# An adaLN block with gated linear attention and routed experts: another order for the first modulation products and the first step's projections

**Trace summary.** One profiled execution on the slowest core, in us unless ns is written; L12 is line 12 of the kernel. 1 busy time (PEld: TensorE's weight loads), 2 busy tenths in 40 slices (PEclk: granted clock), 3 DMA queues, 4 the chain that ended last, 5 costly groups with the idle time before them and its releaser, 6 DMA issues.

```text
span 575.9 us, 12962 instructions
## 1 busy us (share of the span) xinstructions
PE 455.9 (79%) x2720; PEld 364.4 (63%) x2721; DVE 388.9 (68%) x1398; ACT 297.8 (52%) x951; POOL 328.8 (57%) x331
## 2 busy tenths in 40 slices
PE   4889998968996899533108899999989899999940
PEld 3467667655764676521107788987868788788930
DVE  3437789868987898774704455555767677677864
ACT  1264776747674767335003566665646455555630
POOL 2002205777578757877762666666657574766650
PEclk9989999989999999675557999999999999999985
DMA  7398223535253513852224755669687887968635
GB/s 250 79 262 208 57 87 95 200 90 209 51 219 78 208 37 119 201 185 92 101 92 127 256 160 179 186 180 318 192 303 224 292 269 242 300 193 263 183 102 207
DMA packets 60837, 102.17 MB, mean 177 GB/s; under 512 B 10747, under 2 KB 44552, under 8 KB 60352
## 3 DMA queue, kind: packets, MB, share of 16 engines
q1 hardware_dynamic: 37952, 46.97, 29.6%
q0 software_dynamic: 13888, 33.85, 16.7%
q10 hardware_dynamic: 8960, 20.97, 10.5%
HBM read 59.47 MB, written 46.47 MB: 184 GB/s over the span
## 4 chain that ended last, share of the span: by engine, by line
PE 46%; DVE 16%; DMA 13%; issue 11%; ACT 6%; POOL 5%; SPq 1%; ACTq 1%; DVEq 0%; POOLq 0%
PE bank L594 13%; PE bank L607 8%; DMA shared<-routed_rows 7%; PE bank L585 5%; POOL routed_rows L764 5%; PE bank L970 4%; ACT shared L845 3%; DMA weighted_rows<-shared 3%; DVE shared L1141 2%; PE bank L603 2%; PE bank L950 2%; DVE stats L1342 2%; PE bank L930 2%; PE bank L1003 2%; PE bank L958 1%
## 5 line engine op out<-in xcount | busy, mean ns | idle before, releaser
L444 POOL DMA_INDIRECT weighted_rows<-shared x160 | 159.5, 997 | 99.0 <-issue 58.5
L764 POOL DMA_INDIRECT routed_rows<-rows_mem,slot_u x128 | 130.3, 1018 | 38.4 <-issue 38.4
L594 PE MATMUL bank<-gu_sb,shared 128*128 x640 | 134.3, 333 | 1.7 <-issue 1.5
L594 PEld LDWEIGHTS bank<-gu_sb,shared 128*128 128x128 f32 x640 | 101.1, 192 | 5.7 <-issue 4.5
L520 ACT ACTIVATE shared<-bank 128x96 f32<-128x96 f32 x160 | 40.1, 250 | 117.2 <-PE bank L594 115.4
L607 PE MATMUL bank<-shared 96*128 x320 | 97.3, 386 | 0.0
L461 DVE COPY shared<-bank 128x256 f32<-128x256 f32 x160 | 67.4, 421 | 41.4 <-PE bank L585 40.9
L530 ACT ACTIVATE shared<-bank,shared 128x256 f32<-128x256 f32 x160 | 75.7, 473 | 22.7 <-PE bank L607 4.5
L585 PE MATMUL bank<-ident,shared 128*128 128x128 f32 x320 | 63.1, 279 | 22.2 <-DMA shared<-routed_rows 21.9
L469 DVE TENSOR_TENSOR shared<-bank,shared 128x96 f32<-128x96 f32 x160 | 41.1, 257 | 50.1 <-ACT shared L520 45.5
L585 PEld LDWEIGHTS bank<-ident,shared 128*128 128x128 f32 x320 | 44.3, 143 | 42.7 <-issue 17.5
(11 more groups left out here) (176 smaller groups left out, 767.8 us busy)
## 6 DMA issues: line engine op xcount, KB each, us to landing
shared<-routed_rows SPq DMA_DIRECT2D x160, 129.0 KB
rows_mem<-weighted_rows ACTq DMA_DIRECT2D x32, 512.0 KB, 5.9
routed_rows<-rows_mem SPq DMA_DIRECT2D x1, 4128.0 KB, 26.6
x_all<-in_x SPq DMA_DIRECT2D x8, 512.0 KB, 6.5
out<-rows_mem ACTq DMA_DIRECT2D x16, 256.0 KB, 2.7
gu_sb<-in_gu SPq DMA_DIRECT2D x4, 960.0 KB
shared<-in_dw SPq DMA_DIRECT2D x2, 1536.0 KB
weighted_rows<-shared POOLq DMA_INDIRECT x160, 2.8
```

What stands on the lines that cost most here:

```text
L444: pool.indirect_dma_start(out=weighted, out_offset=bass.IndirectOffsetOnAxis(ap=dest[:, k:k + 1].bitcast(U32), axis=0), in_=ye[:, k, :], i ...
L594: ins = pe.matmul(bank[2 + p1][:, 0:2 * I], xeT[:, p1, kt, :], gu_sb[:, bass.ds(known[q - 1 + FETCH], 1), kt * 2 * I:(kt + 1) * 2 * I] .re ...
L764: pool.indirect_dma_start(out=routed, out_offset=bass.IndirectOffsetOnAxis(ap=slot_u[:, par, u:u + 1], axis=0), in_=rows[:, par, c, k, :], ...
```

**Old kernel.**

| | before |
|---|---|
| median of 3 runs | 591.03 us (584.04 to 591.46) |
| the profiled execution's own time | 577.69 us |
| its span | 575.9 us |
| PE, DVE, ACT, POOL busy | 79%, 68%, 52%, 57% |
| chain that ended last, by engine | PE 46%, DVE 16%, DMA 13%, issue 11%, ACT 6%, POOL 5% |
| values of step 0 start | 23.69 us |
| values of step 1 start | 40.99 us |

**Computes.**

```python
mod = (_silu(L0_c) @ L0_wmod).reshape(L0_c.shape[0], 6, 1, -1)          # 8 batches, 6 rows of 256
sa, ca, ga, sb, cb, gb = (mod[:, 0], mod[:, 1], mod[:, 2], mod[:, 3], mod[:, 4], mod[:, 5])
ga = (2 * (ga >= 0) - 1) * jnp.maximum(jnp.abs(ga), 0.25)
gb = (2 * (gb >= 0) - 1) * jnp.maximum(jnp.abs(gb), 0.25)
h = _layernorm(x, axis=-1) * (1 + ca) + sa                              # x: 8 x 512 x 256, float32
x = x + ga * attention(h)                                               # chunked, decayed, 2 heads, chunks of 128
h = _layernorm(x, axis=-1) * (1 + cb) + sb
x = x + gb * experts(h)                                                 # top 4 of 32
```

**Patch.** The first batch of x is read ahead of wmod; wmod comes in three pieces (the columns and 0:2D, then 2D:3D, and 3D:6D last, behind the other weights), and the other weights are issued when x is in. The gate row and its product with the value bias are spread to all partitions for batch 0 by one TensorE product into a bank, and VectorE copies it from there. In step 0 all four projections stand ahead of the values, and the three later rows are computed behind the values; VectorE takes them between `zz` and `lnin`.

```diff
-                sp.dma_start(wmod_sb[:, :, 0:3 * D], wmod[:, :, 0:3 * D]).then_inc(wmod_loaded, 16)
                 sp.dma_start(x_all[:, 0:NC, :], x[0].rearrange("(c p) f -> p c f", p=P)).then_inc(x_loaded, 16)
-                sp.dma_start(wmod_sb[:, :, 3 * D:6 * D], wmod[:, :, 3 * D:6 * D]).then_inc(wmod_loaded2, 16)
+                sp.dma_start(wmod_sb[:, :, 0:2 * D], wmod[:, :, 0:2 * D]).then_inc(wmod_loaded, 16)
+                sp.dma_start(wmod_sb[:, :, 2 * D:3 * D], wmod[:, :, 2 * D:3 * D]).then_inc(wmod_loaded1, 16)
+                sp.wait_ge(x_loaded, 16)
...
                 sp.dma_start(rw_sb[:, :, :], rw).then_inc(loaded, 16)
+                sp.dma_start(wmod_sb[:, :, 3 * D:6 * D], wmod[:, :, 3 * D:6 * D]).then_inc(wmod_loaded2, 16)
...
-                load_fmod(0)
                 load_fmod(1)
...
@@ ScalarE, step @@
                         if not a:
-                            projected(s, par, 0)
-                            projected(s, par, 1)
+                            for g in range(4):
+                                projected(s, par, g)
...
-                    if f:
+                    if f and a:
                         projected(s, par, 2)
...
-                    if f:
+                    if f and a:
                         projected(s, par, 3)
@@ TensorE, ahead of step 0 @@
-                for i, (at, n) in enumerate(((2 * D, D), (3 * D, 2 * D), (5 * D, D))):
+
+                def rows_of(where, at, n):
                     for kt in range(KT):
-                        ins = pe.matmul(bank[4 + i][0:NB, 0:n], c_act[:, 1, kt, :], wmod_sb[:, kt, at:at + n],
+                        ins = pe.matmul(where[0:NB, 0:n], c_act[:, 1, kt, :], wmod_sb[:, kt, at:at + n],
                                         start=kt == 0, stop=kt == KT - 1)
                     ins.then_inc(rows_mm, 1)
-                    if i == 0:
-                        transpose_input(0)
-                        pe.wait_ge(wmod_loaded2, 16)
+                pe.wait_ge(wmod_loaded1, 16)
+                rows_of(bank[4], 2 * D, D)
+                transpose_input(0)
+                pe.wait_ge(gate_rows_ready, 1)
+                pe.matmul(bank[5][:, :], ident[0:NB, 0:1].broadcast_to([NB, P]), mod8[:, 0:2, :].rearrange("p a b -> p (a b)"),
+                          start=True, stop=True).then_inc(fmod_spread, 1)
@@ TensorE, step @@
-                        project(s, 0)
-                        project(s, 1)
-                        pe.wait_ge(rows8_ready, 1)
+                        for g in range(4):
+                            project(s, g)
...
+                    if f and not a:
+                        pe.wait_ge(wmod_loaded2, 16)
+                        rows_of(bank[7], 3 * D, 2 * D)
+                        rows_of(bank[6], 5 * D, D)
+                    if a and not r:
+                        pe.wait_ge(rows8_ready, 1)
                     if a:
                         scores(s, par, 0)
...
-                    if f:
+                    if f and a:
                         project(s, 2)
...
-                    if f:
+                    if f and a:
                         project(s, 3)
+                    if f:
                         transpose_input(s + 1)
@@ VectorE @@
-                dve.wait_ge(rows_mm, 3)
-                gate(1, bank[6][0:NB, 0:D], 4)
-                pre.then(dve.tensor_scalar(mod8[:, 2, :], bank[5][0:NB, D:2 * D], 1.0, None, ALU.add))
-                dve.tensor_copy(mod8[:, 3, :], bank[5][0:NB, 0:D]).then_inc(rows8_ready, 1)
+                dve.wait_ge(fmod_spread, 1)
+                dve.tensor_copy(fmod[:, 0, :, :].rearrange("p a f -> p (a f)"), bank[5][:, :]).then_inc(fmod_loaded[0], 16)
                 dve.wait_ge(fmod_loaded[0], 16)
                 dve.tensor_tensor(wvb[:, 0, :, 0:D], wv_sb[:, :, :], fmod[:, 0, 0:1, :].broadcast_to([P, KT, D]), ALU.mult)\
                     .then_inc(wvb_ready, 1)
+
+                def later_rows():
+                    dve.wait_ge(rows_mm, 3)
+                    gate(1, bank[6][0:NB, 0:D], 4)
+                    pre.then(dve.tensor_scalar(mod8[:, 2, :], bank[7][0:NB, D:2 * D], 1.0, None, ALU.add))
+                    dve.tensor_copy(mod8[:, 3, :], bank[7][0:NB, 0:D]).then_inc(rows8_ready, 1)
@@ VectorE, step @@
                         dve.scalar_tensor_tensor(out=zz[:, :, H:4], in0=zt[:, :, H:4], scalar=-1.0, in1=zt[:, :, H:4],
                                                  op0=ALU.mult, op1=ALU.max).then_inc(z_ready, 1)
+                    if f and not a:
+                        later_rows()
```

More of the change, by code:

```diff
@@ L343, in build @@
         wmod_loaded = sem("wmod_loaded")
+        wmod_loaded1 = sem("wmod_loaded1")
         wmod_loaded2 = sem("wmod_loaded2")
+        fmod_spread = sem("fmod_spread")
         wvb_ready = sem("wvb_ready")
@@ L855, in step @@
                         copy_rows(par, (0, 1))
+                    if f and a:
+                        projected(s, par, 2)
                     if f:
-                        projected(s, par, 2)
                         act.wait_ge(skw_ready, s + 1)
@@ L1058, in step @@
                         pe.transpose(bank[4][:, P:2 * P], logitsT[:, :], ident[:, :]).then_inc(logits_done, 1)
+                    if f and a:
+                        project(s, 3)
                     if f:
-                        project(s, 3)
                         transpose_input(s + 1)
```

**Effect.** The edit cost 1.7% of the run time.

| | before | after |
|---|---|---|
| median of ten runs each, same sessions | 585.75 us (578.53 to 591.46) | 591.16 us (587.39 to 595.32) |
| ratio after to before | | 1.0167, 95% interval 1.0111 to 1.0224 |
| profiled execution's own time, span | 577.69, 575.9 us | 598.47, 596.7 us |
| values of step 0 start, end | 23.69, 27.21 us | 26.26, 29.77 us |
| values of step 1 start | 40.99 us | 48.62 us |

The change makes the kernel slower by about 1.7%. The ratio leaves out executions that lie more than 1.5% above the fastest of their kernel, which takes away five of the ten before and none after; over all ten of each the medians differ by 5.4 us, 0.9%. The profiled execution of after took longer than any of its ten timed ones, and that of before less than any of its ten, so their marks in the first steps are compared here, and their whole lengths are not.

What follows compares the result with a forecast made beforehand. The prediction took one chain through TensorE, VectorE and ScalarE to bound the first 40 us: plus 1.5 us for projections, 4.1 for later rows, 1 to 3 for slow clock, plus 7 in all, giving 598 us, range 588 to 604.

Steps and rivals of the forecast that it cites:

- about 7 us slower, within 2%: Whole kernel: projections plus 1.5 us, later rows plus 4.1, slow clock 1 to 3; within 2% given chance 0.86.
- reading x first gains little: Start of step 0: column products start near 7.6 us instead of 7.04, normalised x comes at about the old time.
- The projections start at about 17.3 us and the values at 25.2, plus 1.5: Step 0 on TensorE: projections start at 17.3 us, not 20.06; four take 7.3; values start at 25.2, not 23.69.
- The later rows ahead of `lnin` cost 4.1 us: Behind step 0's values: VectorE takes the later rows first, so `lnin` comes 5.1 us after the values' end, not 1.07.
- The idle stretch costs 1 to 3 us of slow clock: Lead-in to step 1: TensorE idles about 6 us where projections ran, then runs at clock 0.50, adding 1 to 3 us.
- the predicted 6.6 to 8.6: Delay at step 1: 5.6 us from projections and later rows, plus 1 to 3 us of slow clock.
- The predicted 598 us: Total time of the changed kernel, 588 to 604 us with 8 chances in 10.
- The other side, 588 us by slack ahead of step 1: Strongest opposite case: slack ahead of step 1 absorbs the additions, removed products and read-back save 3 us; no separate chance given.

**Why the prediction was right, with one term too small and a base too high.**

**The forecast: about 7 us slower, within 2%.** The direction and the size held. The measured ratio of 1.0167 (1.0111 to 1.0224) is about 10 us, and 5.4 us by the medians of all runs; step 1 started 7.6 us late. The main cause of the slower time is the longer chain of step 0: the three later modulation rows (2.69 us of products and six VectorE operations) now stand between the values and `lnin`, which comes 5.16 us after the values in place of 1.07, and four projections stand ahead of the values, which end 2.56 us later; TensorE's slow rate after the gap adds 2.1. With both parts put behind the transposed keys, and a store moved that this would have held up, the values of step 1 started at 38.3 us in place of 48.6, and the kernel took 1.0024 of the time before (0.9975 to 1.0072). With the rows and the store placed like this and the four projections left ahead of the values, it took 1.0149, and step 2 started 6.5 us later: the projections' part shows in the totals by itself. The rows' part shows in the marks of the first steps only, as 1.0149 can't be told from the changed kernel's 1.0167. The store was never moved alone, so its own share in the recovery is not known.

**The claim that reading x first gains little.** Right. VectorE could start its statistics at 4.89 us in place of 8.93, and then waited for the column products. The normalised x began at 12.10 us against 12.18.

**The projections start at about 17.3 us and the values at 25.2, plus 1.5.** This term was too small. The start was near, 17.60 us; the four projections took 8.66 us and not 7.3 and a little. TensorE ran at half its rate until about 20.9 us (one instruction of 512 columns each 0.85 us, then each 0.43), where before it had come up at about 19.2. The values came at 26.26, plus 2.57. In six variants of the changed kernel, whose TensorE programs are the same up to the first projection, the rate rose anywhere from before 15.6 us to after 22 us; in the three that have four projections there, these took 8.49, 9.58 and 9.75 us.

**The later rows ahead of `lnin` cost 4.1 us.** Right: 4.09. With the rows moved behind the transposed keys alone the gap was again 1.07 us, and step 1 started at 42.5 us in place of 48.6.

**The idle stretch costs 1 to 3 us of slow clock.** Right: the granted clock was 0.55 from 43.5 to 48.6 us, and the eight transposes and sixteen sums took 4.98 us in place of 2.86, plus 2.1. With the idle filled by useless products they took 2.66 at a clock of 1.00, and 2.85 or 2.86 in the five variants that have projections or the later rows' products in that stretch. What the prediction left out is a gain of 1.15 us, most of it in the transposed keys: slow before (1.81 us for eight, clock 0.50), they ran at full rate in this profile (0.94). The change need not be the reason: with the idle stretch filled, where TensorE's program is the same up to these keys, they took 1.80. The gain happens to cancel the 1.07 us by which the term of the projections was too small. That the sum at step 1, 7.6 us, lies in the predicted 6.6 to 8.6 is in this part luck.

**The predicted 598 us.** The measured median is 591.2, inside 588 to 604. The point was high mainly because it stood on the 591.0 us of the first three runs of the kernel before; over ten runs that kernel's median was 585.75.

**The other side, 588 us by slack ahead of step 1.** There was no slack: step 1 started late by the whole sum, and step 2, at 71.55 against 63.18, by 8.4 us.

What stays open is the part behind step 2. Some 2 us of it come in step 6, with a slower TensorE: the values of step 7 started 10.2 us late where those of step 6 had been 8.3 late. One projection there took 3.41 us in the changed kernel, where the granted clock was 0.54 (191.0 to 198.4 us), and 1.72 before, where it was 1.00 (183 to 190 us). In the kernel with both parts put back and the store moved it took 3.41 us too, and that kernel lost 3 us in this step. The three chains of waits, before, after and with both parts put back:

```profile
185.64 1.72 PE bank L970 x4
...
194.98 3.41 PE bank L978 x4
...
186.21 3.41 PE bank L977 x4
```

With one profile of each it is open whether the change brings this or the kernel before has it in other executions. From the first transposed block of experts to the end, the same code took 271.6 us in the profile before and 281.6 in the profile after, and 273.5 to 280.2 in the six variants, with no order by when it began. So a single profile can't say whether the change costs anything there. Two of the variants took longer than their starts explain even at the lower end of their intervals: by about 5 us with both parts put back, and by 1 us with the rows off the chain and the store moved.

**What to carry to other kernels.**

Work that is taken from ahead of a chain must not be put inside it: three small rows delayed the next link by 4.1 us because the engine that takes them also carries the next link, while behind the chain's last link of that step they delay nothing on that engine. Before work is moved later, follow what else is issued behind it: here a 4.1 MB store was, and a small read stood behind that store in the same queue, so that with the rows moved behind the transposed keys step 1 started 6.1 us earlier and step 2 0.8 us later than in the changed kernel. And an early gap on TensorE has a second price in the products behind it, which is read from the granted clock of that stretch.

**What the runs showed that was not expected.**

A 256 KB read behind a 4,128 KB store in the queue of one engine took 26.2 us from issue to landing, and with the store moved one place back, behind the read, its rows were in by 52.8 us in place of 70.7 (step 1 started at 44.8 and 42.5 us).

Before 20 us the granted clock in the profile's windows does not show the slow rate. In the changed kernel one instruction of 512 columns took about 0.85 us before 20.9 us and 0.43 behind it, while both windows read 1.00:

```profile
17.60:21.00 3.40, 3.40 (x5) 1.50 (x6) 1.39 (x2) 0.00 (x0) 0.00 (x0) 1.00 0.23 77
21.00:26.30 5.30, 5.30 (x14) 2.42 (x13) 0.00 (x0) 2.07 (x4) 0.00 (x0) 1.00 0.00 0
```

So at a kernel's start the rate is better read from the length of equal instructions. The spread product shows it too: its two instructions took 2.07 us in the changed kernel and in the three variants of it that also have four projections ahead of the values, and 1.12 in the three variants that have two, although the programs are alike up to there and it began at 15.1 to 15.8 us in all seven. Whether that is chance, with one profile of each, is open.
